# A shared ring of four PSUM banks for the first attention's preparation, and fp32 sweeps of a recurrence replaced by sweeps over parts and changes

### Which function is being tuned?

```python
# layer 0: attention over positions, per batch, on the channels; x is (4, 64, 32, 32)
q, k, v = wq @ xf, wk @ xf, wv @ xf                  # (32, 1024) each
x = x + wo @ (softmax(k.T @ q, axis=2) applied to v)
# layer 1: causal attention with 8 heads on 1024 tokens of 64 channels, per batch
t = t + causal_attention(layernorm(t)) @ Wo
# layer 2: a recurrence over the 1024 tokens
Wx = batchnorm(layernorm(t) @ W.T) * gamma + beta
y[0] = sigmoid(Wx[0]);  y[n] = sigmoid(Wx[n] + y[n-1] @ V.T)
t = t + y
```

### What was edited?

Up to slot 64 preparation products and aux steps take the next of four banks in program order, whoever used it before (`RING`); behind that slot the old banks are used. Steps of the first layer norm move by a few slots. In the recurrence the first fp32 sweep becomes one with fp16 parts: `wx16`, its low part, V's low part times y and V times y, summed in PSUM. Three sweeps then add only V times the fp16 change of y to what stands in PSUM, with VectorE forming the change. A last fp32 sweep stays. The fourth chunk of `wx16` is made second, and four of eight transposes ahead of the batch norm's averages move behind them.

```diff
@@ -24,14 +24,17 @@
 HALVES = B * NC + B * H * NC
-ST_RING, MX_RING, P_RING, E_RING, Q_RING, S_RING = 3, 2, 10, 10, 3, 4
+ST_RING, P_RING, E_RING, Q_RING, S_RING = 3, 10, 10, 3, 4
 LAG = 6
 HALF_SWEEPS = 5
-FULL_SWEEPS = 5
+DELTA_SWEEPS = 4
 RESIDUAL_LIMIT = 2.0 ** -19
@@ -70,7 +73,8 @@
-TWO_BANKS_BEFORE = 64
+RING_BEFORE = 64
@@ -90,8 +94,8 @@
 LN1_SLOT, LN1_PACE = (22, 66, 96), (0, 1, 2)
-LN1_START_SLOT = (24, 75, 129)
-LN1_APPLY_SLOT = (27, 81, 148, 220)
+LN1_START_SLOT = (22, 75, 129)
+LN1_APPLY_SLOT = (23, 80, 136, 214)
 KEY_SLOTS = ((32, 34), (88, 92), (154, 160), (226, 232))
@@ -298,11 +302,15 @@
         v16 = sb("v_fp16", [P, P], f16)
+        v16_lo = sb("v_fp16_low", [P, P], f16)
+        wx16_lo = p_hi[:].rearrange("p r c -> p (r c)")[:, 0:2 * N]
         y16 = [sb(f"y_fp16_{i}", [P, 2, N + 1], f16) for i in range(2)]
                for i in range(2)]
+        ya, yb = y32[(DELTA_SWEEPS - 1) % 2], y32[DELTA_SWEEPS % 2]
         zsw = x16[:].bitcast(f32).rearrange("p (k c) -> p k c", k=4)
@@ -397,10 +408,14 @@
         LAST_SLOT = ITEMS + LAG
-        FIRST_BANKS = ST[0], ST[1], ST[2], OT[1]
+        FIRST_BANKS = ST[0], ST[1], ST[2], OT[0]
+        RING = MX[0], MX[1], AUX, OT[1]
+        def prep_bank(m):
+            return RING[BANK_OF["prep", m]]
         def aux_bank(m):
-            return OT[1] if m < TWO_BANK_STEPS and m % 2 else AUX
+            return RING[BANK_OF["aux", m]]
         def output_bank(half):
@@ -431,15 +446,19 @@
+        def pe_wait_bank(user):
+            if user is not None:
+                nc.tensor.wait_ge(s_prep_used if user[0] == "prep" else s_aux_used, user[1] + 1)
         def pe_split_product(o, stationary, moving):
             _, v, k = PREPS[m]
-            if m >= MX_RING:
-                nc.tensor.wait_ge(s_prep_used, m - MX_RING + 1)
-            o, q = MX[m % MX_RING], q_hi[v % Q_RING]
+            pe_wait_bank(BANK_HAD["prep", m])
+            o, q = prep_bank(m), q_hi[v % Q_RING]
             t, part = k // NC, k % NC
@@ -454,13 +473,14 @@
             _, v, k = PREPS[m]
-            nc.tensor.wait_ge(s_prep_used, m + 2 - MX_RING)
+            for r in range(2):
+                pe_wait_bank(BANK_HAD["prep", m + r])
             for r in range(2):
                         end = (at + tiles) * P
-                        nc.tensor.matmul(MX[(m + r) % MX_RING][:, end - P:end], identbf[:], masks[:, 1, :],
+                        nc.tensor.matmul(prep_bank(m + r)[:, end - P:end], identbf[:], masks[:, 1, :],
                                          start=not opened, stop=False, skip_group_check=True)
@@ -474,7 +494,7 @@
                 for r in range(2):
-                    last[r] = nc.tensor.matmul(MX[(m + r) % MX_RING][:, at * P:(at + tiles) * P],
+                    last[r] = nc.tensor.matmul(prep_bank(m + r)[:, at * P:(at + tiles) * P],
                                                q[rows(r), t * P:(t + 1) * P],
@@ -540,7 +560,7 @@
                         if half == B * NC + 1:
-                            nc.tensor.wait_ge(s_aux_used, TWO_BANK_STEPS)
+                            pe_wait_bank(OUTPUT_BANK_HAD)
                         elif 1 <= half <= B * NC:
@@ -577,10 +597,7 @@
             bank = aux_bank(m)
-            if m >= TWO_BANK_STEPS:
-                nc.tensor.wait_ge(s_aux_used, m)
-            elif m > 1:
-                nc.tensor.wait_ge(s_aux_used, m - 1)
+            pe_wait_bank(BANK_HAD["aux", m])
             if what == "conv_matrix":
@@ -693,13 +710,12 @@
                                  start=True, stop=True).then_inc(s_wxp, 1)
-            for k in (3, 2):
-                pe_transposes(T2_BANKS[k], tok, k).then_inc(s_t2, 1)
+            pe_transposes(T2_BANKS[3], tok, 3).then_inc(s_t2, 1)
             pe.wait_ge(s_bn1, 1)
             pe.wait_ge(s_wxc, 1)
-            for k in range(2):
+            for k in (2, 0, 1):
                 pe_transposes(T2_BANKS[k], tok, k).then_inc(s_t2, 1)
@@ -707,22 +723,38 @@
                     if w == 0:
-                        pe.wait_ge(s_wx16, k + 1)
+                        pe.wait_ge(s_wx16, max(WX16_ORDER.index(x) for x in range(k + 1)) + 1)
                     pe.wait_ge(s_y, 4 * w + k + 1)
                     nc.tensor.matmul(V_BANKS[k][:], v16[:], yp, start=False, stop=True).then_inc(s_v, 1)
-            for w in range(FULL_SWEEPS):
+            for w in range(DELTA_SWEEPS):
                 for k in range(4):
-                    pe.wait_ge(s_y, 4 * (HALF_SWEEPS + w) + k + 1)
-                    yp = y32[w % 2][:, k // 2, (k % 2) * CW:(k % 2) * CW + CW]
-                    nc.tensor.matmul(V_BANKS[k][:], ffn_w[:, 1, :], yp, start=True, stop=True).then_inc(s_v, 1)
+                    o = V_BANKS[k]
+                    if w == 0:
+                        pe.wait_ge(s_wx16_lo, k + 1)
+                        pe.wait_ge(s_y, 4 * HALF_SWEEPS + k + 1)
+                        nc.tensor.matmul(o[:], ident16[:], wx16[:, k * CW:(k + 1) * CW], start=True, stop=False,
+                                         skip_group_check=True)
+                        nc.tensor.matmul(o[:], ident16[:], wx16_lo[:, k * CW:(k + 1) * CW], start=False, stop=False,
+                                         skip_group_check=True)
+                    else:
+                        pe.wait_ge(s_dl, 4 * (w - 1) + k + 1)
+                    yp = y16[(HALF_SWEEPS + w) % 2][:, k // 2, (k % 2) * CW:(k % 2) * CW + CW]
+                    if w == 0:
+                        nc.tensor.matmul(o[:], v16_lo[:], yp, start=False, stop=False, skip_group_check=True)
+                    nc.tensor.matmul(o[:], v16[:], yp, start=False, stop=True, skip_group_check=True) \
+                        .then_inc(s_v, 1)
+            for k in range(4):
+                pe.wait_ge(s_y, 4 * (HALF_SWEEPS + DELTA_SWEEPS) + k + 1)
+                yp = ya[:, k // 2, (k % 2) * CW:(k % 2) * CW + CW]
+                nc.tensor.matmul(V_BANKS[k][:], ffn_w[:, 1, :], yp, start=True, stop=True).then_inc(s_v, 1)
             pe.wait_ge(s_dm, 1)
             f = pe.value_load(flag[0:1, 0:1], min_val=0, max_val=1)
-            yl = y32[FULL_SWEEPS % 2]
+            yl = yb
             with pe.If(f > 0):
@@ -823,28 +855,31 @@
             for k in range(4):
+                if k == 3:
+                    act.wait_ge(s_wx16, 2)
                 for cols, src in wx_parts(k):
             for w in range(HALF_SWEEPS):
-                dst = y16[(w + 1) % 2] if w < HALF_SWEEPS - 1 else y32[0]
+                dst = y16[(w + 1) % 2]
                 for k in range(4):
                                          V_BANKS[k][:], ACT.Sigmoid).then_inc(s_y, 1)
-            for w in range(FULL_SWEEPS):
-                dst = y32[(w + 1) % 2]
+            for w in range(DELTA_SWEEPS):
                 for k in range(4):
-                    act.wait_ge(s_z, 4 * w + k + 1)
-                    nc.scalar.activation(dst[:, k // 2, 1 + (k % 2) * CW:1 + (k % 2) * CW + CW],
-                                         zsw[:, k, :], ACT.Sigmoid).then_inc(s_y, 1)
+                    act.wait_ge(s_v, 4 * (HALF_SWEEPS + w) + k + 1)
+                    nc.scalar.activation(chunk(y32[w % 2], k), V_BANKS[k][:], ACT.Sigmoid).then_inc(s_y, 1)
+            for k in range(4):
+                act.wait_ge(s_z, k + 1)
+                nc.scalar.activation(chunk(yb, k), zsw[:, k, :], ACT.Sigmoid).then_inc(s_y, 1)
             act.wait_ge(s_flag, 1)
             f = act.value_load(flag[0:1, 0:1], min_val=0, max_val=1)
-            yl = y32[FULL_SWEEPS % 2]
+            yl = yb
             with act.If(f > 0):
@@ -1101,7 +1136,8 @@
                 nc.vector.memset(y32[i][:, :, 0:1], 0.0)
-            nc.vector.tensor_copy(v16[:], ffn_w[:, 1, :])
+            link(nc.vector.tensor_copy(v16[:], ffn_w[:, 1, :]))
+            nc.vector.tensor_tensor(out=v16_lo[:], in0=ffn_w[:, 1, :], in1=v16[:], op=ALU.subtract)
             dve.wait_ge(s_wxc, 1)
@@ -1134,16 +1170,15 @@
             for dst, done in ((wx16, s_wx16), (wx, s_wx)):
-                for k in range(4):
-                    if k == 3 and dst is wx16:
-                        dve.wait_ge(s_y, 4)
+                if dst is wx:
+                    dve.wait_ge(s_y, 4)
+                for k in WX16_ORDER if dst is wx16 else range(4):
                     for cols, src in wx_parts(k):
                     ins.then_inc(done, 1)
-            ya, yb = y32[(FULL_SWEEPS - 1) % 2], y32[FULL_SWEEPS % 2]
-            ALL = 4 * (HALF_SWEEPS + FULL_SWEEPS)
+            ALL = 4 * (HALF_SWEEPS + 1 + DELTA_SWEEPS)
             def out_add(k):
@@ -1154,19 +1189,26 @@
                                                op=ALU.max, apply_absolute_value=True)
-            dve.wait_ge(s_wx, 4)
+            for k in range(4):
+                dve.wait_ge(s_wx, k + 1)
+                nc.vector.tensor_tensor(out=wx16_lo[:, k * CW:(k + 1) * CW], in0=wx[:, k * CW:(k + 1) * CW],
```

(44 more changed lines are left out.)

### What did one profiled run look like?

How to read it: one execution, slowest core, us unless ns; L and a number is a source line. 1 busy time by engine, 2 the same in 40 slices (tenths; PEclk the granted TensorE clock), 3 DMA queues, 4 the chain that set the end, 5 groups by cost and what they waited for, 6 DMA issues and landing times.

```text
span 579.8 us, 16681 instructions
## 1 busy us (share of the span) xinstructions
PE 502.2 (87%) x6775; PEld 329.1 (57%) x6775; DVE 401.0 (69%) x908; ACT 431.2 (74%) x832; POOL 424.9 (73%) x463
## 2 busy tenths in 40 slices
PE   4699887797889999978999998998999998886794
PEld 1266554465657667555665756666566665654341
DVE  6868776768667786848667687666768776138557
ACT  2478774776868887867888888787888887783683
POOL 3857863666797887988797898899789799993002
PEclk9989997999999999989999999999999999996798
DMA  8100000000000000000000000000000000000001
GB/s 237 54 2 3 2 19 1 2 3 1 1 21 3 2 3 3 2 2 19 3 3 1 4 3 1 21 2 3 1 3 3 3 1 2 3 1 2 0 1 72
DMA packets 3579, 7.44 MB, mean 13 GB/s; under 512 B 1168, under 2 KB 1456, under 8 KB 3376
## 3 DMA queue, kind: packets, MB, share of 16 engines
q1 hardware_dynamic: 3056, 5.34, 3.4%
q10 hardware_dynamic: 448, 1.05, 0.5%
HBM read 4.22 MB, written 1.05 MB: 9 GB/s over the span
## 4 chain that ended last, share of the span: by engine, by line
PE 50%; DVE 19%; POOL 14%; ACT 10%; issue 5%; DMA 1%; DVEq 0%; SPq 0%; POOLq 0%; ACTq 0%
PE bank L517 9%; POOL probs_low L1208 8%; ACT probs_high L747 7%; DVE attn_partial_max L868 6%; PE bank L477 6%; PE bank L550 5%; PE bank L554 4%; DVE conv_partial_max L862 3%; PE bank L558 3%; PE bank L720 3%; PE bank L556 3%; PE bank L435 2%; PE bank L502 2%; PE bank L463 2%; PE bank L436 2%
## 5 line engine op out<-in xcount | busy, mean ns | idle before, releaser
L1208 POOL TENSOR_TENSOR probs_low<-probs,probs_high 128x512 f16<-128x512 f32 x288 | 327.8, 1158 | 85.2 <-ACT probs_high L747 83.9
L743 ACT ACTIVATE probs<-bank 128x512 f32<-128x512 f32 x352 | 215.0, 612 | 87.8 <-PE bank L517 65.3
L868 DVE TENSOR_REDUCE attn_partial_max<-bank 128x1 f32<-128x512 f32 (+2 forms) x288 | 185.4, 686 | 100.8 <-PE bank L477 100.1
L747 ACT ACTIVATE probs_high<-bank 128x512 f16<-128x512 f32 x288 | 177.1, 615 | 0.0
L554 PEld LDWEIGHTS bank<-values_high,probs_high 128*128 128x128 f16 x1152 | 105.9, 99 | 67.7 <-issue 39.2
L554 PE MATMUL bank<-values_high,probs_high 128*128 128x65 f16 x1152 | 128.6, 197 | 9.9 <-POOL probs_low L1208 6.0
L556 PE MATMUL bank<-values_low,probs_high 128*128 128x64 f16 x1152 | 127.3, 194 | 0.0
L558 PE MATMUL bank<-values_high,probs_low 128*128 128x65 f16 x1152 | 126.8, 194 | 0.0
L556 PEld LDWEIGHTS bank<-values_low,probs_high 128*128 128x128 f16 x1152 | 107.1, 99 | 4.0 <-issue 1.0
L558 PEld LDWEIGHTS bank<-values_high,probs_low 128*128 128x128 f16 x1152 | 107.2, 98 | 0.0
L550 PE MATMUL bank<-values,probs 128*128 128x65 f32 x512 | 72.4, 280 | 0.8 <-POOL probs_low L1208 0.8
(11 more groups left out here) (180 smaller groups left out, 727.9 us busy)
## 6 DMA issues: line engine op xcount, KB each, us to landing
x_channels<-in_x_cm SPq DMA_DIRECT2D x6, 256.0 KB, 7.5
tokens<-in_x_tm SPq DMA_DIRECT2D x1, 1024.0 KB, 10.3
out<-ln_channels SPq DMA_DIRECT2D x4, 256.0 KB, 2.0
attn_weights<-in_attn_w ACTq DMA_DIRECT2D x1, 512.0 KB, 6.7
attn_keys_split<-attn_keys_high SPq DMA_DIRECT2D x4, 128.0 KB, 2.3
attn_keys_split<-attn_keys_low SPq DMA_DIRECT2D x4, 128.0 KB, 2.7
queries_high<-minus_max_rows SPq DMA_DIRECT2D x32, 2.0 KB
x_channels<-in_x_cm ACTq DMA_DIRECT2D x2, 128.0 KB, 2.9
```

What stands on the lines that cost most here:

```text
L743: ins = nc.scalar.activation(e32[:, i % E_RING, :], o[:], ACT.Exp, scale=scale)
L747: ins = nc.scalar.activation(p_hi[:, i % P_RING, :], o[:], ACT.Exp, scale=scale)
L868: nc.vector.reduce_max(dst, o[:].rearrange("p (n w) -> p n w", n=n), AX).then_inc(s_prep_used, 1)
L1208: nc.gpsimd.tensor_tensor(out=p_lo[:, i % P_RING, :], in0=e32[:, i % E_RING, :], in1=p_hi[:, i % P_RING, :], op=ALU.subtract).then_inc(s_r ...
```

### What were the times without the change?

| | us |
|---|---|
| time, median of three (lowest, highest) | 577.02 (576.43, 578.83) |
| the profiled execution: its own time, its span | 581.56, 579.8 |
| TensorE busy, of the span | 502.2 (87%) |
| VectorE busy | 401.0 (69%) |
| ScalarE busy | 431.2 (74%) |
| GpSimd busy | 424.9 (73%) |
| mean granted TensorE clock | 0.967 |

### What did the forecast say?

It took no engine as full in the first 110 us, with waits among TensorE, VectorE and ScalarE, and TensorE's fp32 sweeps as holding the tail. 577 less 4.5, 1, 1.2 and 3.4 gave near 567; predicted 567.5 us, range 561.5 to 573.

### Faster or slower?

New time over old: 0.9835, so faster.

The changed kernel takes 568.58 us, the median of four runs from 567.64 to 568.97, against 577.33 us of before in the same comparison: 8.75 us less, a ratio of 0.9835 with a 95% interval of 0.9805 to 0.9866. The profiled execution took 568.85 us, its span is 567.0 us.

What follows compares the result with a forecast made beforehand.

Steps and rivals of the forecast that it cites:

- The step on the first attention: First 110 us: four shared banks shorten waits for banks and products, saving 4 to 5 us, about half of the two.
- should mostly go: First attention: the 7.0 us that the products' weight loads wait for a bank VectorE has not read mostly disappears.
- the transposes keep their wait: First attention: the eight max transposes, waiting 9.5 us, need the last row maximum whatever the number of banks.
- Products run two further ahead: First attention: four shared banks let products run two further ahead, so the bank wait goes and VectorE's gaps shrink.
- The step on the first layer norm's slots: First attention: normalising the first keys a few slots earlier gives perhaps 1 us.
- The step on the tail: Tail: 1.2 us saved ahead of the sweeps and 3.4 us in the sweeps.
- The fp32 sweeps: Tail: five fp32 sweeps' 17.45 us become 14 us: 7.0 for parts and last sweep, about 7 for three between.
- The moved transposes: Tail: with four of eight transposes moved, VectorE's 0.90 us wait for the averages' matmul shrinks by about 0.4 us.
- The new order of the fp16 chunks: Tail: of a weight load's 1.44 us wait for the fourth fp16 chunk, the new order frees about 0.8 us.
- a forecast sum of 4.6: Tail: the forecast savings of 1.2 us ahead of the sweeps and 3.4 us in the sweeps.
- The other side: Clock drops, last fp32 sweep takes twice 3.49 us, shared banks cost 4 us: about 580 us; chance of slower 0.05.
- The fear that shared banks make products wait for side steps: First attention, part of the slower case: products wait for projections that three engines release, costing 4 us.

### Why the time fell by 8.75 us, and what the prediction got right and wrong

**The main cause.** The larger gain is in the first attention, and it comes from sharing four banks that were there already, not from having more of them. With only the sharing undone (two banks for the products whose row maxima VectorE takes, two for the side steps, such as projections, values and keys, the rest of the change kept) the kernel took 580.85 us where the kernel before took 579.01 in the same comparison; the whole change took 568.58, against 577.33 of before beside it. The sharing alone (the ring), put into the kernel before, gave a ratio of 0.9879, 7.0 us. The traces show the place. From the first to the eighth half of outputs that VectorE scales, the bulk of the first attention, the changed kernel needs 80.4 us. With the banks divided two and two it needs 90.1 us, at a granted clock of 0.93 in part of it; the old division with the new tail alone, at 1.00 from 40 to 112 us as in the changed kernel, needed 87.8.

In this stretch the kernel already prepares the second attention, and those waits shrank: VectorE idles 10.4 us before the row maxima of that preparation with two and two and 4.8 us with the ring, and the weight loads of its masks idle 6.6 and 1.5 us. The kernel's program gives TensorE one order, so an instruction whose bank is still unread holds up those behind it. With fixed shares either kind of work can be the one that waits. With three banks for products and one for side steps the masks' loads idle only 2.8 us, but the loads of two side steps, values and projections, idle 7.9 us in the same stretch (0.8 with two and two), VectorE's maxima of the first attention 10.6 us (3.9), and that kernel was the slowest, 584.06 us.

**The step on the first attention was right that sharing gains, but it named the wrong wait and its size was low.** It counted 4 to 5 us, called about half of two waits: 7.0 us of weight loads of the first attention's products for a bank, and 9.9 us of VectorE for products. The 7.0 us "should mostly go". They did not: these loads idled 10.7 us in all before and 10.2 after, and now 6.4 us of it are for results of side steps. Most of that wait lies ahead of the first scaled half, where it stayed the same in sum (8.8 and 8.7 us) and where the traces with the ring and with banks two and two do not differ clearly (38.8 to 41.2 us and 40.3 to 41.4). VectorE's gap did shrink, to 5.2 us. What gave the gain was left out: the products that prepare the second attention, whose masks' loads idled 6.2 us before and 1.5 after. The ring alone measured 7.0 us by the clock; between the first and the eighth scaled half it saved 6.4 us against a trace with the same granted clock from 40 to 112 us (1.00), and 9.8 us against the profiled execution of before, whose clock was lower there. That the transposes keep their wait was right (9.5 us for a row maximum before, 9.2 after; their weight loads idle 11.0 us in both), but no part of the gain turned up at them. "Products run two further ahead" was the wrong picture: the run with three banks for products is the counterexample.

**The step on the first layer norm's slots failed.** It counted 1 us of gain from normalising earlier. The wait of the first keys' transposes for GpSimd, 1.8 us before, did go, but no stage shows a gain beyond the spread of the traces: with the ring the first attention took 81.5 us with the old slots, and 80.4 and 82.1 us in two kernels with the new early slots. And the change also moved the normalisation for the third and fourth batch from slots 148 and 220 to 136 and 214, in the second attention, and the prediction passed over this. GpSimd also makes the low parts of the probabilities that TensorE needs next, and makes none while it normalises. The normalisation for the third batch lasts 6.6 us at either slot; its move costs 0.4 to 1.6 us. The move for the fourth batch costs 1.7 us: between the two of VectorE's reciprocals around it 19.54 us pass instead of 17.81, and TensorE waits there for low parts, which it did not before. In the traces the second attention takes 391.4 to 391.8 us with the new slots and 387.7 to 388.5 with the old: about 3 us given back. With only the two late slots put back it took 389.4 us. By clocked times the cost shows only with the divided banks (ratio 1.0031 with the new slots, 0.9955 with the old); with the ring, 567.92 us with the old slots against 568.58 is too close to tell.

**The step on the tail was right in its mechanism.** The fp32 sweeps were forecast to go from 17.45 to 14 us; they take 13.67. The new sweep in fp16 parts indeed costs what an fp32 sweep does (four fp16 matmuls a chunk, about 0.215 us apart, some 3.44 us in all against 3.49), and the three sweeps that add only changes run at VectorE's pace, 0.61 us a subtraction. The moved transposes took VectorE's wait for the averages from 0.90 to 0.75 us in this pair, against 0.4 us forecast; over all traces it is 0.72 and 0.90 us with the old order and 0.54 to 0.75 with the new. The transposes are no longer what it waits for: the averages' weight load starts as soon as VectorE's mean and variance are there, and their two matmuls took 0.59 us here and 0.38 in the traces with the shortest wait. The new order of the fp16 chunks gave more than the 0.8 us forecast: from the batch norm's affine (its last scaling, which makes these chunks) to the first full-precision matmul it took 13.05 us before and 11.62 after, and 11.5 to 11.8 in every trace with the new order. From the 71st of the 72 scaled halves to the end the time fell from 52.25 to 46.83 us in the pair of traces, against a forecast sum of 4.6.

**The other side did not come.** Short matmuls with gaps were feared to drop the clock before the last fp32 sweep. In the stretch of the sweeps that add only changes TensorE is busy 3.74 of 6.00 us and the granted clock stays 1.00; the two stretches ahead of it show the start of the sweeps (busy time by engine, then the clock) of the changed kernel:

```profile
533.50:537.50 4.00, 3.04 (x7) 0.80 (x8) 3.20 (x7) 4.00 (x8) 0.00 (x0) 0.58 0.00 0
537.50:545.00 7.50, 7.50 (x34) 2.68 (x32) 3.93 (x8) 7.50 (x17) 0.00 (x0) 0.99 0.00 0
...
549.20:555.20 6.00, 3.74 (x11) 1.07 (x12) 5.54 (x10) 5.99 (x12) 0.00 (x0) 1.00 0.00 0
```

The kernel before, from the start of its sweeps:

```profile
541.00:547.80 6.80, 5.24 (x12) 1.53 (x13) 4.75 (x11) 5.78 (x10) 0.00 (x0) 0.51 0.00 0
547.80:554.10 6.30, 6.30 (x29) 2.47 (x27) 0.00 (x0) 6.05 (x14) 0.00 (x0) 0.98 0.00 0
```

Before, an idle gap of 1.44 us fell into the first sweep and the half clock of 1.2 GHz lasted to 547.8 us, 6.7 us after the affine; after, the full clock is there 4 us behind it. In the new order the clock is worth little there: in the three traces in which it was 1.00 from the affine on, the first sweeps took 11.54 or 11.55 us, against 11.62 here. The Trainium skill, page "TensorE: Matmul & The Clock Gate", section "Part 1: The HAM clock gate (the "warmup" mystery)", says that the throttled state is the default and activity releases it; the trace agrees, 0.58 in the first 4 us and 0.99 after them. The fear that shared banks make products wait for side steps came true in part: 6.4 us of the products' loads' idle time now name results of side steps, but the idle time as a whole did not grow (10.7 us before, 10.2 after).

**Why the sum came out.** 567.5 us was forecast and 568.58 measured, in part by luck, for two errors cancel: the ring gave 7.0 us for 4.5, at a wait that was not counted, and the slots cost up to 3 us where they were to give 1.

**What stays open.** The tail's worth: 5.3 us by the stages of the traces, but 3.25 us between the medians of two kernels that differ only in it (571.17 and 567.92), and 2.6 us by the ratio of the tail alone (0.6 to 4.5 by its interval). The ring's worth: 7.0 us added to the kernel before, but about 11 us when it is undone in the changed kernel (ratio 1.0031 against 0.9835). The clocked runs of one kernel spread over several us (572.5 to 580.05 with the new tail alone), and one traced execution of each kernel can't show where.

### What carries over to other kernels?

When several kinds of work pass through one engine in one program order, try letting each take the next of all banks instead of fixed shares: here, with the same four banks, the sharing was worth 7 us or more, and moving a bank from one kind to the other made it worse. Before crediting a wait in a list, look in which stage it lies: the largest wait for a bank here lay ahead of the stage that gained. When a step is moved to an earlier slot, look at which engine runs it and what that engine feeds in the new place; here an earlier start of something not yet needed held up TensorE. Split a program by marks that every version has, here the reciprocals, before crediting a part of a change.

### What did the runs show that was not expected?

- The same code took different times in one stage: with the old division the stage from the first to the eighth scaled half took 91.26 us in one trace (granted clock 0.86 from 88 to 112 us) and 87.82 in another (1.00). 1.5 us of the difference came back before the ninth. Whether the clock or the idle time came first is not shown.
- TensorE kept its full clock (1.00) through 6 us in which it was busy only 62% of the time with matmuls 0.39 us long every 0.60 us.
- GpSimd's normalisation block of 6.6 us in the second attention left TensorE 4.49 us busy in 8, and the granted clock of the 8 us after it was 0.70. In the kernel before, with the block at its old place, it was 4.29 us and 0.85.
